# A convolution moved behind its projection, roots on another engine, a new written order, and scatters that wait for TensorE

### Which function is being tuned?

```
q, k, v = silu(causal_conv4(x @ Wq)), silu(causal_conv4(x @ Wk)), silu(causal_conv4(x @ Wv))   # per channel, 4 taps
q, k = q / norm(q), k / norm(k)                     # per head of 32
beta = sigmoid(x @ Wb)
A = sum over heads of (beta k)_i . k_j              # chunks of 64 tokens
T = (I + tril(A, -1))^-1 ;  W = T (beta k) ;  U = T (beta v)
scan over chunks: u_i = U_i - W_i diag(S);  o = q_i diag(S) + (q_i . k_i on the diagonal) u_i;  S += k_i^T u_i
o = o * rsqrt(mean(o*o) + 1e-5) * g ;  x1 = layernorm(x + o @ Wo)
```

### What was edited?

*Projection first.* `y{k,v,q}` is one matmul of 512 columns each, weights stationary, so the result has channels on partitions. `bt` does beta in four small matmuls. `c{m}` on ScalarE scales the last tap, `d{m}1` to `d{m}3` on VectorE add the other taps from PSUM, `t{m}` transposes back (4 transposes), `silu{m}` reads that.

```diff
-                        mm = pe.matmul(ps[:, 0:m], xc[n][:, at:at + P], tap[:, k, 0:m], start=(k == KS - 1), stop=(k == 0))
+                        pe.matmul(y_bank(m)[:, :], w_qkv[:, COLS[m]], xc[n][:, :], start=True, stop=True).then_inc(S.y_mm, 1)
+                    if op == f"t{m}":
+                        turned(y_bank(m), lambda i: blk(conv[j], i)).then_inc(S.turn_mm, 1)
...
+                        act.activation(conv[j], y_bank(m)[:, :], ACT.Copy,
+                                       scale=conv_w[:, j, KS - 1:KS]).then_inc(S.tap0_done, 1)
...
+                            dve.scalar_tensor_tensor(out=conv[j][:, k:L], in0=y_bank(m)[:, 0:L - k],
+                                                     scalar=conv_w[:, j, KS - 1 - k:KS - k], in1=conv[j][:, k:L],
+                                                     op0=ALU.mult, op1=ALU.add).then_inc(done, 1)
```

```diff
+                        act.activation(head_rt[:, 16 * j:16 * (j + 1)], head_ss[:, 16 * j:16 * (j + 1)],
+                                       ACT.Sqrt).then_inc(S.hrt_done, 1)
...
+                        dve.reciprocal(head_rn[:, 16 * j:16 * (j + 1)], head_rt[:, 16 * j:16 * (j + 1)]).then_inc(S.hrn_done, 1)
```

*No address check.* Empty rows go to 2,048 sink rows ahead of the results:

```diff
-                                            y_sb[q % YRING][:, i, :], None, bounds_check=B * L * PLACES - 1,
-                                            oob_is_err=False).then_inc(ys[q % YRING], 16)
+                                            y_sb[q % YRING][:, i, :], None).then_inc(ys[q % YRING], 16)
...
-                    dve.tensor_scalar(go_to[:, 4 * q:4 * q + 4], w_at[q % W_RING][:, :, 1], float(NOWHERE), None, ALU.add).then_inc(S.go_done, 1)
+                    dve.tensor_tensor(go_to[:, 4 * q:4 * q + 4], w_at[q % W_RING][:, :, 1],
+                                      const[:, K_SINK + 4 * (q % YRING):K_SINK + 4 * (q % YRING) + 4], ALU.max).then_inc(S.go_done, 1)
```

*Scatters wait.* In part one some scatters wait for a count of TensorE's operations, in part two three of four:

```diff
+PACE = {0: ("sd_mm", 2), 2: ("a_mm", 3), 4: ("y_mm", 11), 6: ("y_mm", 12), 8: ("z_mm", 12), 10: ("turn_mm", 11),
+        12: ("ont_mm", 2), 14: ("z_mm", 14), 16: ("inv_mm", 14), 18: ("logit_mm", 2), 20: ("z_mm", 15),
+        22: ("kt_mm", 4), 24: ("beta_mm", 5), 28: ("kbt_mm", 4), 30: ("a_mm", 4)}
...
+                if n in PACE:
+                    done, per = far[PACE[n][0]]
+                    pool.wait_ge(done, min(per * a + PACE[n][1], per * B))
...
+                    if i == 1:
+                        pool.wait_ge(S.gu_mm, min(m + 3, LAST))
+                    if i == 2:
+                        pool.wait_ge(S.xt_mm, turns(min(m + 4, LAST - 1)))
+                    if i == 3:
+                        pool.wait_ge(S.ye_mm, min(m + 2, LAST))
```

More of the change, by code:

```diff
@@ L81 @@
 K_CHUNK = K_UNIT + TILES
-K_ALL = K_CHUNK + 4
+K_SINK = K_CHUNK + 4
+K_ALL = K_SINK + 4 * YRING
 CYCLE = 145
[L87 to L97, removed]
@@ L143, in block_program @@
         zero = sb("zero", [P, RW])
-        xc = [sb(f"xc{n}", [P, KS + L]) for n in range(2)]
+        xc = [sb(f"xc{n}", [P, L]) for n in range(2)]
         x_res = sb("x_res", [P, NT, D])
@@ L168, in block_program @@
         half_tanh, score, choice, masked, replaced, tour1, tour2, rw, e24m, key_a, key_b, ranked = (part(256) for _ in range(12))
+        conv = [part(512) for _ in range(3)]
         assert taken[0] <= ARENA, taken[0]
         taken[0] = 0
-        RING, YRING, W_RING = 4, 4, 6
         x1s, act_s = [part(512) for _ in range(2)], part(1024)
@@ L350, in steps @@
             def steps(a, op):
[L351 removed]
+                if op == "siluk" and a + 1 < B:
                     load_columns(a + 1)
@@ L518, in steps @@
                     act.activation(neg_a_t, fa[:, :], ACT.Copy).then_inc(S.nat_done, 1)
+                for k in range(LEVELS - 1):
+                    if op == f"cpt{k}":
+                        act.wait_ge(S.invt_mm, (LEVELS - 1) * a + k + 1)
+                        if k == 0 and a >= 2:
+                            act.wait_ge(S.tr_mm, a - 1)
+                        act.activation(inv_t[n], fa[:, :], ACT.Copy).then_inc(S.invt_done, 1)
                 for k in range(1, LEVELS):
@@ new lines, in steps @@
+                if op == "bt":
+                    pe.wait_ge(xc_in[n], 16 * (a // 2 + 1))
+                    if a == 0:
+                        pe.wait_ge(S.wvq_in, 64)
+                    else:
+                        pe.wait_ge(S.qkv_act, bank_free(a, "b"))
+                    for i in range(NT):
+                        mm = pe.matmul(y_bank("b")[:, i * NH:(i + 1) * NH], blk(xc[n], i), w_qkv[:, QKV:QKVB], start=True, stop=True)
+                    mm.then_inc(S.beta_mm, 1)
+                if op == "kt":
+                    pe.wait_ge(S.qk_done, 2 * a + 1)
+                    if a >= 1:
+                        pe.wait_ge(S.inv_done, LEVELS * a)
+                    turned(fc, lambda i: qkv[n][:, i, D:2 * D]).then_inc(S.kt_mm, 1)
@@ L1326, in _ @@
             pe.wait_ge(S.ntl_done, 3)
-            pe.matmul(pa[0:E, 4:5], const[0:E, K_CUM:K_CUM + E], fore_in[0:E], start=True, stop=True).then_inc(S.cum_mm, 1)
+            pe.matmul(pa[0:E, 4:5], const[0:E, K_CUM:K_CUM + E], fore_in[0:E], start=True, stop=True).then_inc(S.col_mm, 1)
             pe.wait_ge(S.cut_done, 3)
```

416 lines of the change are left out of this document (217 added, 199 removed).

### What did one profiled run look like?

How to read it: one execution, slowest core, us unless ns; L and a number is a source line. 1 busy time by engine, 2 the same in 40 slices (tenths; PEclk the granted TensorE clock), 3 DMA queues, 4 the chain that set the end, 5 groups by cost and what they waited for, 6 DMA issues and landing times.

```text
span 868.7 us, 17014 instructions
## 1 busy us (share of the span) xinstructions
PE 698.5 (80%) x4968; PEld 606.5 (70%) x4968; DVE 489.8 (56%) x1679; ACT 322.0 (37%) x867; POOL 548.9 (63%) x558
## 2 busy tenths in 40 slices
PE   5689797979888786767799998999897888961395
PEld 3567676767676666644587898988797887960385
DVE  2437878787777777755756663444334433430275
ACT  2224233333424242313043564664545536420032
POOL 0000277777777777676777777777777777777241
PEclk9898989897979796959579998999989989895599
DMA  8202041414141413111354444444434434311695
GB/s 199 77 1 89 15 140 59 144 62 142 59 142 60 137 52 107 51 61 47 98 149 123 118 122 126 117 108 130 115 102 127 110 100 115 104 41 51 263 408 215
DMA packets 89949, 97.47 MB, mean 112 GB/s; under 512 B 21836, under 2 KB 73780, under 8 KB 89859
## 3 DMA queue, kind: packets, MB, share of 16 engines
q1 hardware_dynamic: 67043, 58.45, 23.5%
q0 software_dynamic: 20992, 36.74, 12.5%
q10 hardware_dynamic: 1824, 1.19, 0.5%
HBM read 55.02 MB, written 42.34 MB: 112 GB/s over the span
## 4 chain that ended last, share of the span: by engine, by line
PE 38%; DVE 22%; issue 15%; POOL 12%; DMA 7%; SPq 2%; ACT 2%; POOLq 0%; ACTq 0%; DVEq 0%
POOL y_dram L463 12%; DMA y_dram<-arena 4%; PE fa L1215 3%; PE fc L1140 3%; PE pb L1165 3%; PE pa L1165 2%; PE fb L1140 2%; PE ba L1145 2%; DMA arena<-y_dram 2%; DVE arena L720 2%; PE fa L1145 2%; PE bb L1140 1%; PE bb L1361 1%; PE ba L1361 1%; PE fb L1382 1%
## 5 line engine op out<-in xcount | busy, mean ns | idle before, releaser
L463 POOL DMA_INDIRECT y_dram<-arena x272 | 266.4, 979 | 83.4 <-issue 73.8
L444 POOL DMA_INDIRECT rows_dram<-rows x256 | 256.9, 1004 | 97.6 <-issue 76.4
L435 POOL TENSOR_TENSOR rstd<-var_eps,minus_half 128x2 f32<-128x2 f32 (+1 forms) x24 | 25.3, 1055 | 132.6 <-DVE var_eps L662 132.6
L618 ACT ACTIVATE arena<-weights 128x176 f32 x384 | 99.0, 337 | 13.8 <-DVE arena L1025 13.2
L1079 DVE TENSOR_TENSOR arena<-bb,arena 128x512 f32<-128x512 f32 x34 | 23.5, 691 | 75.5 <-DMA y_dram<-arena 70.9
L1140 PE MATMUL fb<-arena 128*128 128x128 f32 x384 | 53.7, 284 | 14.6 <-DVE arena L720 14.0
L1140 PEld LDWEIGHTS fb<-arena 128*128 128x128 f32 x384 | 48.8, 195 | 20.9 <-DVE arena L720 13.5
L1079 DVE TENSOR_TENSOR arena<-ba,arena 128x512 f32<-128x512 f32 x34 | 23.5, 690 | 67.1 <-DMA y_dram<-arena 63.3
L1140 PEld LDWEIGHTS fc<-arena 128*128 128x128 f32 x384 | 50.0, 197 | 15.2 <-ACT arena L522 7.7
L607 ACT ACTIVATE arena<-fb 88x512 f32<-88x512 f32 x39 | 23.1, 592 | 99.3 <-PE fc L1382 89.2
L1361 PE MATMUL bb<-weights,arena 88*128 x336 | 47.9, 293 | 14.4 <-DVE arena L1113 13.8
(11 more groups left out here) (295 smaller groups left out, 1472.6 us busy)
## 6 DMA issues: line engine op xcount, KB each, us to landing
arena<-y_dram SPq DMA_DIRECT2D x16, 1024.0 KB, 12.1
arena<-rows_dram SPq DMA_DIRECT2D x192, 76.0 KB
weights<-experts SPq DMA_DIRECT2D x16, 608.0 KB
arena<-rows_dram SPq DMA_DIRECT2D x128, 38.0 KB
y_dram<-arena POOLq DMA_INDIRECT x272
rows_dram<-rows POOLq DMA_INDIRECT x256, 2.3
xc<-x_chan SPq DMA_DIRECT2D x8, 256.0 KB, 3.9
x_res<-x_tok SPq DMA_DIRECT2D x8, 256.0 KB, 3.0
```

Source lines behind the costliest of these rows:

```text
L435: pool.tensor_tensor(rstd[b % 2][:, 0:tiles], var_eps[b % 2][:, 0:tiles], minus_half[:, 0:tiles], ALU.pow).then_inc(S.rstd_done, 1)
L444: pool.indirect_dma_start(rows_dram, bass.IndirectOffsetOnAxis(ap=slot_of(a)[:, i, k:k + 1], axis=0), rows[:, NT * a + i, :], None).then_i ...
L463: pool.indirect_dma_start(y_dram, bass.IndirectOffsetOnAxis(ap=go_to[:, t:t + 1], axis=0), y_sb[q % YRING][:, i, :], None, bounds_check=B ...
L618: ins = act.activation(w_here[n % 2][:, (parts(q) * i + h) * 2 * I:(parts(q) * i + h + 1) * 2 * I], weights[:, bass.ds(at[i], 2 * I)], ACT ...
```

### What were the times without the change?

| | |
|---|---|
| median of 3 runs | 868.43 us (867.42 to 872.18) |
| profiled execution | span 868.7 us, first to last instruction; no other time of it is given |
| TensorE / weight loads | 698.5 / 606.5 us busy |
| VectorE, ScalarE, GpSimd | 489.8, 322.0, 548.9 us busy |
| part one, per batch | 44.6 us |
| DMA | 97.47 MB, mean 112 GB/s |

### Faster or slower?

Change in run time: -2.3%.

The changed kernel takes 849.77 us (median of 4, 847.57 to 850.11) against 868.82 us (4 runs) for the kernel before: ratio 0.9772, 95% interval [0.9747, 0.9797]. That is 19 us faster, where 8.8 were forecast; the direction is right, the size is not. The time is that of the first rival, "GpSimd never waits", which was worked out to 850. The profiled execution has a span of 845.8 us (868.7 before). A span is some 1.8 us less than the time of its execution, and the profiled execution of the kernel after is the fastest of its four (847.57); so of the 22.9 us between the two spans some 4 are chance, and the medians tell 19.

The account below looks back on a forecast made before the run. GpSimd was taken as the bound from 103 to 810 us, in the first part only just. 868.7 - 4.4 (earlier shared-expert sum) - 4.4 (address check) = 859.9, say 860; range 847 to 880, the forecast's own 853 to 867.

Parts of the forecast that it names:

- the first rival: GpSimd never waits between first and last scatter: table loads hide, other engines run at 41 us; 850 us, chance 0.17.
- table loads in part one: ScalarE switching between Sqrt and Silu/Tanh six times a batch: 7.7 us, mostly hidden, 1 us per batch on the path.
- first logits, first scatter: Start of the kernel: first logits at 91 us (86.57 before), first row scatter 18 later, at 109 (102.77 before).
- period: Time per batch in part one: 42.6 us, bounds 41.7 (table loads all hidden) and 46.5 (three switches on the path).
- end of the row scatters: GpSimd, part one: batch 6's last 14 scatters wait for the last logits; end 61 us behind these, at 450.
- last shared-expert sum: VectorE, end of part one: at 419 us, 4.4 earlier than before; only these 4.4 reach the end.
- GpSimd waits near the eighth quad: Result stage: a GpSimd wait near the eighth quad, listed among what would show the forecast right.
- check: Result scatters without address check: 240 after 501 us save 0.019 us each, 4.6; taken as 4.4, other end 0.
- waits in part one and two: Scatters' new waits for TensorE's progress: in part two cost 0, bound 3.9 us once, as TensorE is ahead.
- The handover: From TensorE's last rank matmul to VectorE's last shared-expert sum: a chain of 21 us instead of 10.6.
- The rule for the end: From the scatter at 501.28 us the kernel follows TensorE, so only the shared-expert sum's 4.4 us reach the end.
- two signs of being wrong: Prediction called wrong if the period is above 44.4 us or GpSimd never waits between its first and last scatter.

Follow-up runs that it names:

- experiment 1: Changed kernel with Tanh in place of Sqrt in all four roots of part one, so the table loads go: 844.47 us, ratio 0.9698.
- Experiment 7: Changed kernel with VectorE's first step, `prep`, moved to just ahead of the shared experts' and slots' work: 842.97 us, ratio 0.9675.
- Experiment 4: Kernel before with only the layernorm root of part one moved off GpSimd (Sqrt on ScalarE, reciprocal on VectorE), old slots: 881.41 us, ratio 1.0141.
- experiment 3: Changed kernel without the scatters' waits for TensorE's progress: in part one 848.45 us, ratio 0.9739; in another kernel, in part two, 848.93 us, ratio 0.9755.

### Why was the prediction too small?

Step by step, forecast and measured:

| step | forecast | measured |
|---|---|---|
| busy per batch: TensorE, VectorE, ScalarE | 32.8, 35.6, 24.8 | 32.2, 35.2, 25.8 (mean of three) |
| table loads in part one | 48, 1 us a batch on the path | 50 behind the first, 1.0 |
| first logits, first scatter | 91, 109 | 89.2, 107.2 |
| period | 42.6 | 40.8 four times, then 39.8, 39.0, 36.1 |
| last logits | 389 | 367.5 |
| end of the row scatters | 450, 61 behind the last logits | 442.7, 75 behind |
| last logits to last rank matmul | 9 | 10.4 |
| last rank matmul to last sum | 21 | 29.3 |
| last shared-expert sum | 419 | 407.1 |
| sum to first transpose | 14 | 13.6 |
| GpSimd waits near the eighth quad | yes, for the tile | yes, 0.67 us where 0.30 is usual |
| check | 4.4 | 5.5 |
| waits in part one and two | 0 and 0 | within the noise |

**The failed step is the period.** I took one figure, 42.6, seven times, which gives 389.2. The last logits came 21.7 us earlier. 1.8 of that is the start (`prep` began at 13.05, where I had 15 to 18). Another 7.1 is the steady period: (252.56 - 89.23) / 4 = 40.8. The lower bound that I gave, 41.7, was GpSimd's, and that engine can't hold the others back: its row scatters wait for TensorE, while no step of a batch waits for a scatter (only the three early shared-expert sums do, on VectorE at the end). My own walk round the cycle had said 40 to 42, and 1 for the tables; the measured period is at its lower end, 39.8 without the tables (experiment 1, 86.76 to 246.10) and 40.8 with them. The last 12.9 come from three shorter periods. The new order overlaps 4.8 cycles, so the last batches have no successor whose work they must let through: VectorE is busy 35.2 us in a steady period and 20.9 in the last, TensorE 32.2 and 22.9 (windows above). The fifth period, 39.8, still has nearly all of the work, so this accounts for the last two, not for it. I had noted the overlap and used it for the start only. Before, the last two periods were the longest (46.1 and 48.0 us, to 403.75); the shared experts' work stands there.

The same error stands behind the row scatters. I had the last 14 of batch 6 wait for the last logits, and so their end 61 us behind these. They did not wait: GpSimd was later than all others, and its own line, 107.2 + 335.5, gives the 442.7.

**The handover was priced too low,** in the other direction. Four pairs of gate and up matmuls stand behind the last rank matmul (each L1336 row above is half a pair); I had counted two, at 1.7. Two more pairs at 1.9 are 3.8 us. And the granted clock in the stretch from 377 to 408 us is 0.67 (window of the kernel after):

```profile
377.00:408.00 31.00, 23.16 (x86) 13.44 (x86) 10.93 (x38) 5.24 (x8) 23.68 (x25) 0.67 0.24 73
```

TensorE had stood idle for 8.39 us ahead of the rank matmul. The same two gate matmuls take 2.0 us in the first two rows and 1.1 in the last two, which makes the first two pairs 1.8 longer each, 3.6; a down-projection takes 3.79 or 1.95, where I used 2.5 for each of three, with 3.78 in my own rows set aside as "at the low clock". So 29 us and not 21, which took back 8 of the 20 by which the last rank matmul was early.

**The rule for the end held, where TensorE's line leads.** "From there the kernel follows TensorE" turns the measured sum into 868.7 - 16.3 - 5.5 = 846.9; the span is 845.8. Experiment 7 shows it again: 5.3 earlier there, 4.9 at the end. Experiment 1 shows the limit: the sum 6.3 earlier, the span 2.9, since GpSimd's line was the later one. In the kernel after the two lines, 107.2 + 335.5 for GpSimd and the eighth tile, meet within a microsecond. VectorE finishes that tile there at 482.76 (timeline),

```profile
482.07 0.69 DVE L1120 TENSOR_TENSOR arena<-ba,arena 128x512 f32<-128x512 f32 x1
```

and the scatter starts 0.76 us later, at 483.52, as much as behind the same line in experiment 7 (477.58 and 478.34). So its idle 0.67, although the view says "issue", is a wait for the tile, 0.4 us longer than the usual preparation.

**The first rival's 850** has its mechanism right, but for one point: its row scatters end at 443 (442.7), its sum is at 409 (407.1), the others run at 41 (40.8). Its condition that the loads hide was off by the 1 us a batch. That the time meets 849.8 so closely is partly luck: all my sums start from a span, 868.7, and give a span, and the sums' 850 belongs beside the 845.8 of the profiled execution, or some 848 for a median one. The remark that spans need no correction was wrong by the same 1.8 us. The forecast's 860 is so 12 to 14 us too high, not 10.

Neither of my two signs of being wrong came up, a period above 44.4 or a GpSimd that never waits (it waits 3.4 us beyond the usual in the first batch): I had put none below the forecast.

**What bound the kernel before** was wrong. I called GpSimd the bound of part one, "only just", and booked 21.7 us of roots and waits to it. Experiment 4 removes them and gains nothing, and in the kernel before itself GpSimd waits ahead of every root, 14.2 us in seven times. The forecast did not rest on it, since I took the period from the order; but it made me think that 41.7 was a floor for all engines.

**No drain behind a table load.** With a table load followed by its activation at 22.41 + 1.28 = 23.69 against 23.70, and the way back likewise (23.94, 25.23), this trace shows 1.28 us a switch and nothing behind it. Of the 50 loads behind the first, 44 start within 0.02 us of the end of the activation before, 34 are followed as closely by the next, and 28 have both. The rule of the Trainium skill (ScalarE: Activation LUTs, What ACT_TABLE_LOAD costs) has 1.38 of drain besides; the measurement decides against it here. Under what conditions the 1.38 shows, no run here tells.

Left open: how much of the 3.8 us per batch (44.6 to 40.8) is TensorE's smaller work and how much the new slots. The run that would separate them, the old operations in an equally deep order, was not tried.

### What carries over to other kernels?

A period taken for a pipelined loop is set by the engines that wait on each other; an engine that only consumes is no floor for them. Find the loop before adding up, and count first and last passes by themselves, as a deep overlap drains faster than it runs. An operation on an engine outside the loop (a root behind scatters) costs its queue, not its duration, and a table load costs little (1.0 us for six) or all of its 1.28 us, by what stands behind it. Before trusting a stage's idle time as that engine's own cost, ask what would be late next if it were gone.

### What did the runs show of the chip?

- The address check of a scatter of 128 rows costs 0.025 us on GpSimd (983 and 958 ns over 272 scatters).
- Scatters of 128 rows go at one per 1.26 us at best (0.96 + 0.30), but single ones take up to 2.26 us (341.63 us, kernel after). What VectorE does when they start decides it. In the kernel with no waits in part one, GpSimd and then VectorE (timelines):

```profile
139.56 1.93 POOL L474 DMA_INDIRECT rows_dram<-rows  x1 [0.30 <-issue]
...
147.06 0.96 POOL L474 DMA_INDIRECT rows_dram<-rows  x1 [0.30 <-issue]
148.32 1.34 POOL L474 DMA_INDIRECT rows_dram<-rows  x1 [0.30 <-issue]
```

```profile
139.10 0.68 DVE L786 TENSOR_TENSOR arena<-arena 128x512 f32<-128x512 f32 x1
...
146.82 0.68 DVE L810 TENSOR_TENSOR arena<-arena,ba 128x512 f32<-128x512 f32 x1
...
148.13 0.69 DVE L805 TENSOR_TENSOR arena<-arena 128x512 f32<-128x512 f32 x1
```

L786 and L805 have both inputs in SBUF, L810 reads one from a PSUM bank (`ba`). In five batches a scatter starts 0.24 us into L810 and takes 0.96, the next starts 0.19 into L805 and takes 1.34: same engine, same width, another place of one input. In four batches one starts 0.46 into L786 and takes 1.93. The 131 row scatters that start while VectorE has no TENSOR_TENSOR or SCALAR_TENSOR_TENSOR in hand all take 0.96. That is what a shared way to SBUF would do. The Trainium skill (GPSIMD Engine Reference, Specifications) says that the two engines share their SBUF interfaces and that VectorE instructions with two SBUF inputs contend; it gives no size. The trace agrees. Here it is at most 1.3 us for one scatter, and 4 us over the stage, as much as the waits cost that avoid it (experiment 3): in the kernel after only one scatter instead of four meets L786 at that point.
